# Cross-attention and FFN on one core: gate steps, start-up banks and first weight conversions placed anew

**Trace summary.** One profiled execution on the slowest core, in us unless ns is written; L12 is line 12 of the kernel. 1 busy time (PEld: TensorE's weight loads), 2 busy tenths in 40 slices (PEclk: granted clock), 3 DMA queues, 4 the chain that ended last, 5 costly groups with the idle time before them and its releaser, 6 DMA issues.

```text
span 1789.1 us, 37126 instructions
## 1 busy us (share of the span) xinstructions
PE 1694.3 (95%) x13668; PEld 1273.2 (71%) x13668; DVE 1358.2 (76%) x2993; ACT 1192.0 (67%) x2072; POOL 1143.2 (64%) x994
## 2 busy tenths in 40 slices
PE   6769899999999999999999999999999999999998
PEld 4546676777767777776767777777777767777776
DVE  3577987878887787887778788777878777788754
ACT  4566767667666666767676676767667677666654
POOL 1348776667657666665766666676676766666654
PEclk7779999999999999999999999999999999999999
DMA  4433231221222122131212213122221312212110
GB/s 139 147 102 125 83 119 42 72 84 48 90 60 79 59 84 80 34 107 60 78 60 84 80 36 106 55 79 64 73 82 43 106 48 66 72 50 70 42 47 24
DMA packets 100052, 133.10 MB, mean 74 GB/s; under 512 B 11440, under 2 KB 44272, under 8 KB 99872
## 3 DMA queue, kind: packets, MB, share of 16 engines
q1 hardware_dynamic: 96000, 130.06, 23.4%
q10 hardware_dynamic: 3872, 0.68, 0.2%
HBM read 97.14 MB, written 33.55 MB: 73 GB/s over the span
## 4 chain that ended last, share of the span: by engine, by line
PE 74%; DVE 9%; ACT 5%; POOL 4%; issue 3%; DVEq 3%; ACTq 1%; POOLq 0%
PE zpsum L989 31%; PE ypsum L974 24%; PE bank L1151 4%; PE bank L1135 3%; PE bank L1121 2%; PE bank L1107 2%; PE bank L1079 2%; PE bank L1046 2%; POOL ybuf L443 2%; POOL ylo L426 2%; PE bank L1070 1%; PE bank L1024 1%; DVE dmat L767 1%; PE bank L1030 1%; DVE gate_e L903 1%
## 5 line engine op out<-in xcount | busy, mean ns | idle before, releaser
L426 POOL TENSOR_TENSOR ylo<-ybuf,yhi 128x512 fp32r<-128x512 f32 x256 | 329.2, 1286 | 302.8 <-ACT yhi L546 302.2
L974 PE MATMUL ypsum<-hhi,w 128*128 128x512 f32 x1024 | 447.3, 437 | 32.8 <-DVE ybuf L747 13.7
L443 POOL TENSOR_TENSOR ybuf<-ybuf,vhalf 128x512 f32<-128x512 f32 x256 | 358.2, 1399 | 74.5 <-DVE vhalf L747 73.2
L989 PE MATMUL zpsum<-w2h,yhi 128*128 128x512 f32 x1024 | 401.8, 392 | 3.7 <-POOL ylo L426 3.5
L974 PE MATMUL ypsum<-hlo,w 128*128 128x512 f32 x1024 | 402.7, 393 | 0.0
L989 PE MATMUL zpsum<-w2l,yhi 128*128 128x512 f32 x1024 | 402.1, 393 | 0.0
L989 PE MATMUL zpsum<-w2h,ylo 128*128 128x512 f32 x1024 | 400.5, 391 | 0.0
L532 ACT ACTIVATE ybuf<-ypsum,b1c,s1c 128x512 f32<-128x512 f32 x256 | 198.1, 774 | 258.2 <-PE ypsum L974 172.7
L747 DVE SCALAR_TENSOR_TENSOR ybuf<-ypsum,s1c,ybuf 128x512 f32<-128x512 f32 x256 | 190.9, 746 | 142.4 <-PE ypsum L974 84.2
L974 PEld LDWEIGHTS ypsum<-hhi,w 128*128 128x128 f32 x1024 | 191.9, 187 | 136.7 <-issue 40.6
L747 DVE SCALAR_TENSOR_TENSOR vhalf<-ypsum,s1c,vhalf 128x512 f32<-128x512 f32 x256 | 191.2, 747 | 82.9 <-PE ypsum L974 78.2
(11 more groups left out here) (161 smaller groups left out, 2653.5 us busy)
## 6 DMA issues: line engine op xcount, KB each, us to landing
vaug<-in_ctx_dram SPq DMA_DIRECT2D x64, 256.0 KB, 3.7
xres<-in_x_dram SPq DMA_DIRECT2D x64, 256.0 KB, 2.7
resid_scratch<-xres SPq DMA_DIRECT2D x64, 256.0 KB, 2.1
rin<-resid_scratch SPq DMA_DIRECT2D x64, 256.0 KB, 4.5
out_dram<-rin SPq DMA_DIRECT2D x64, 256.0 KB, 3.3
xin<-in_x_dram SPq DMA_DIRECT2D x60, 256.0 KB, 2.8
cin<-in_ctx_dram SPq DMA_DIRECT2D x60, 256.0 KB, 2.7
early_x<-in_L_ffn_fc_q_dram SPq DMA_DIRECT2D x16, 256.0 KB, 3.9
```

Source lines behind the costliest of these rows:

```text
L426: pool.tensor_tensor(ylo[:, (u - 1) % YD, :], ybuf[:, (u - 1) % 2, :], yhi[:, (u - 1) % YD, :].bitcast(F32), ALU.subtract).then_inc(ylo_re ...
L443: pool.tensor_tensor(ybuf[:, u % 2, :], ybuf[:, u % 2, :], vhalf[:, :], ALU.add).then_inc(v_ready, 1)
L974: last = pe.matmul(ypsum[k % 2][:, :], w1[:, k, j * P:(j + 1) * P], ht[:, n % 2, k, :], start=ht is hhi, stop=ht is hlo)
L989: last = pe.matmul(zpsum[m][:, :], yt, wt[:, j, :], start=j == 0 and wt is w2h and yt.tensor is yhi[:, 0, :].tensor, stop=j == NJ - 1 and ...
```

**Starting point.**

| | before |
|---|---|
| median of 3 runs | 1790.64 us (1790.53 to 1791.07) |
| the profiled execution's own time | 1790.91 us |
| its span in the profile | 1789.1 us |
| TensorE busy | 1694.3 us, 95% |
| VectorE busy | 1358.2 us, 76% |
| ScalarE busy | 1192.0 us, 67% |
| GpSimd busy | 1143.2 us, 64% |
| mean granted TensorE clock | 0.982 |

**Computes.**

```python
def _mlstm_cell(q, k, v, igate_w, igate_b, fgate_w, fgate_b, ln_scale):
    ifg = jnp.concatenate([q, k, v], axis=-1)
    ig = (ifg @ igate_w.T + igate_b).T
    fg = (ifg @ fgate_w.T + fgate_b).T
    log_f = jax.nn.log_sigmoid(fg)
    cs = jnp.cumsum(log_f, axis=1)
    log_D = jnp.where(mask, cs[:, :, None] - cs[:, None, :], -jnp.inf) + ig[:, None, :]
    max_log_D = jnp.max(log_D, axis=-1, keepdims=True)
    C = jnp.einsum('hsd,htd->hst', qh, kh) / np.sqrt(DH) * jnp.exp(log_D - max_log_D)
    normalizer = jnp.maximum(jnp.abs(C.sum(axis=-1, keepdims=True)), jnp.exp(-max_log_D))
    h = jnp.einsum('hst,htd->hsd', C / (normalizer + EPS), vh)
    return layernorm(h) * ln_scale

def _dequant(q, scales, g):
    return ((q - 128.0).reshape(K // g, g, N) * scales[:, None, :]).reshape(K, N)

x = x + mlstm(layernorm(x), ctx, ctx)
h = layernorm(x) * gamma + beta
y = silu(h @ dequant(fc1) + b1)
out = x + 0.5 * (y @ dequant(fc2) + b2)
```

**Patch.** The positions of the start-up steps, of the gate steps and of several steps of a chunk are changed. In a batch's gates the running maximum and what hangs on it move from position 13 of slot -1 to slot 0, and one step of the split (side_b) is cut in two. ScalarE issues a one-element Exp ahead of the wait of the first attention exponential behind a batch's logarithm. At the start a one-element Ln stands at the head of ScalarE, constants are loaded from SyncE's queue instead of ScalarE's, the transposes of the first chunks (T_OWN of them) write into the FFN's two ypsum banks, and the first chunks' decay arguments and scores (S_OWN of them) into two zpsum banks, each with its own short list of waits. The fc1 weights' conversions by ScalarE go to every fourth position instead of four in one slot; the shift's matmuls use one zpsum bank. The matmuls themselves and their number are unchanged, and LAGP, the position of the FFN's first unit, stays 92.

```diff
@@ -25,42 +25,42 @@
 
 STAGE = {
 
-    "T": (-4, 0), "h": (1, 3), "upd": (1, 6), "hT": (2, 6), "inter": (0, 9), "arg": (0, 11), "score": (0, 13),
-
-    "T_act": (-4, 1), "qn_act": (-5, 13), "exp": (0, 11), "hn": (2, 0), "r": (1, 15), "hhi": (2, 6),
-
-    "hlo": (2, 7), "hint": (0, 9), "weigh": (0, 14), "hout": (1, 4), "state": (1, 6), "h_stats": (1, 5),
-    "hs": (1, 8), "x1": (1, 11), "o_stats": (1, 11), "coef": (1, 13), "x_stats": (-5, 8), "q_norm": (-5, 12),
-
-    "norm": (1, 4), "b2": (2, 0), "h_rstd": (1, 8), "rstd": (1, 11), "kg": (1, 0), "decay": (0, 7), "mask": (0, 11),
-
-    "x_in": (-5, 0), "c_in": (-5, 4), "v_in": (0, 11), "x_res": (1, 3), "res": (1, 14),
+    "T": (-4, 0), "h": (1, 3), "upd": (1, 5), "hT": (2, 6), "inter": (0, 9), "arg": (0, 11), "score": (0, 13),
+
+    "T_act": (-4, 1), "qn_act": (-5, 14), "exp": (0, 11), "hn": (2, 3), "r": (1, 14), "hhi": (2, 6),
+
+    "hlo": (2, 7), "hint": (0, 10), "weigh": (0, 14), "hout": (1, 4), "state": (1, 6), "h_stats": (1, 6),
+    "hs": (1, 8), "x1": (1, 10), "o_stats": (1, 11), "coef": (1, 13), "x_stats": (-5, 11), "q_norm": (-5, 12),
+
+    "norm": (1, 4), "b2": (2, 1), "h_rstd": (1, 9), "rstd": (1, 11), "kg": (1, 0), "decay": (0, 9), "mask": (0, 11),
+
+    "x_in": (-6, 13), "c_in": (-5, 5), "v_in": (0, 12), "x_res": (1, 4), "res": (1, 13),
 }
 
 GATE = {
     "G1": (-1, 2), "G1_act": (-1, 2), "G2": (-1, 8), "G2_act": (-1, 9), "lf": (-1, 10), "cum": (-1, 11),
-    "gmax": (-1, 13), "nm": (-1, 13), "side_a": (-1, 14), "side_b": (0, 0), "side_c": (0, 1), "exps": (0, 1),
-    "fl": (0, 3), "rside": (0, 6), "ET": (0, 7), "fac": (0, 7),
+    "gmax": (0, 0), "nm": (-1, 15), "side_a": (0, 0), "side_b": (0, 1), "side_b2": (0, 2), "side_c": (0, 4),
+    "exps": (0, 1), "fl": (0, 3), "rside": (0, 6), "ET": (0, 7), "fac": (0, 7),
 }
 
 FIRST = {
-    "h": 16, "upd": 18, "hT": 36, "inter": 8, "arg": 6, "score": 12, "exp": 9, "hn": 33, "r": 31, "hhi": 37,
-    "hlo": 39, "hint": 17, "weigh": 10, "hout": 18, "state": 22, "h_stats": 22, "hs": 24, "x1": 25, "o_stats": 25,
-    "coef": 29, "norm": 23, "h_rstd": 23, "kg": 17, "decay": 4, "mask": 9, "v_in": 4, "x_res": 16, "res": 28,
+    "h": 16, "upd": 18, "hT": 36, "inter": 10, "arg": 8, "score": 8, "exp": 12, "hn": 29, "r": 31, "hhi": 37,
+    "hlo": 39, "hint": 22, "weigh": 15, "hout": 18, "state": 19, "h_stats": 21, "hs": 24, "x1": 24, "o_stats": 24,
+    "coef": 27, "norm": 21, "h_rstd": 21, "kg": 17, "decay": 15, "mask": 12, "v_in": 9, "x_res": 17, "res": 32,
     "b2": 32,
 }
 FIRST_GATE = {
-    "G1": -13, "G1_act": -10, "G2": -10, "G2_act": -9, "lf": -5, "cum": -4, "gmax": -2, "nm": -4, "side_a": -1,
-    "side_b": -1, "side_c": 3, "exps": 2, "fl": 2, "rside": 6, "ET": 5, "fac": 3,
+    "G1": -13, "G1_act": -10, "G2": -10, "G2_act": -7, "lf": -4, "cum": -2, "gmax": -2, "nm": -2, "side_a": -2,
+    "side_b": -2, "side_b2": -2, "side_c": 1, "exps": 4, "fl": 4, "rside": 7, "ET": 5, "fac": 4,
 }
 FIRSTS = 4
 
 
-W1_SLOT, W2_POS, SHIFT_POS = 1, 75, 3
+W1_SLOT, W2_POS, SHIFT_POS = 1, 77, 2
 W2_STEP = 5
 WARM = 16
 
-BIAS_AT, HALVES_AT = (-2, 14), (0, 0)
...
         ypsum = [pb("ypsum0"), pb("ypsum1")]
-        zpsum = [pb(f"zpsum{m}") for m in range(SIDE)]
-
-        l_const, l_gw, l_bias, l_s1c, l_b1 = sem("l_const"), sem("l_gw"), sem("l_bias"), sem("l_s1c"), sem("l_b1")
...
+
+        T_OWN = sum(place("T", t) < LAGP for t in range(NS))
+        S_OWN = sum(place("score", c) < LAGP + LAG2 - 8 for c in range(NS))
+
+        def turn_banks(t):
+            return (ypsum[0], ypsum[1]) if t < T_OWN else (bankA, bankB)
+
+        def score_banks(c):
+            return zall[:, 0:2, :] if c < S_OWN else bank[:, :, :]
+
+        def shared(stage, s, pos, at):
+
+            n = past(stage, s, pos, at)
+            return n if n > (T_OWN if stage == "T" else S_OWN) else 0
+
         def gates_past(step, s, pos, at):
             return sum(before(gate_place(step, n), step, POS * s + pos, at) for n in range(NB))
...
+
+        back_to_exp = {min(c for c in range(NS) if place("exp", c) >= gate_place("G2_act", n)) for n in range(NB)}
 
         slots = range(-4, (LAGP + 4 * NU + LAG2 + 4) // POS + 1)
...
 
         def w1_due(s, pos):
 
-            i = KT * (s - W1_SLOT) + (pos - 4) // 2
-            return (i,) if pos in (4, 6, 8, 10) and 0 <= i < NJ else ()
+            i, k = divmod(POS * (s - W1_SLOT) + pos - 1, POS // KT)
+            return (i,) if k == 0 and 0 <= i < NJ else ()
 
...
 
-            q, at = divmod(POS * (s - W1_SLOT) + pos - 10 - SHIFT_POS - after, POS)
+            q, at = divmod(POS * (s - W1_SLOT) + pos - 13 - SHIFT_POS - after, POS)
             return q if at == 0 and 0 <= q < KT else -1
...
+
+            sp.dma_start(s1raw, s1.rearrange("k (j p) -> (k j) p", p=P)).then_inc(l_s1c, 16)
+            for q, gb in enumerate((igate_b, fgate_b)):
+                sp.dma_start(gbraw[:, q, :],
+                             gb.rearrange("(o h) -> o h", o=1).broadcast_to([P, NH])).then_inc(l_gb, 16)
+            sp.dma_start(lnsc[:, :], ln_scale.rearrange("(o d) -> o d", o=1).broadcast_to([P, D])).then_inc(l_const, 16)
+            sp.dma_start(b2h[:, :], b2.rearrange("(o d) -> o d", o=1).broadcast_to([P, D])).then_inc(l_const, 16)
+            sp.dma_start(gcol[:, :], gamma.rearrange("(k p) -> p k", p=P), allow_slow_non_contiguous=True).then_inc(l_bias, 16)
+            sp.dma_start(bcol[:, :], beta.rearrange("(k p) -> p k", p=P), allow_slow_non_contiguous=True).then_inc(l_bias, 16)
...
-            act.dma_start(s1raw, s1.rearrange("k (j p) -> (k j) p", p=P)).then_inc(l_s1c, 16)
-            for q, gb in enumerate((igate_b, fgate_b)):
-                act.dma_start(gbraw[:, q, :],
...
-            act.dma_start(b1c[:, :], b1.rearrange("(k p) -> p k", p=P), allow_slow_non_contiguous=True).then_inc(l_b1, 16)
+
+            act.wait_ge(c_ready, 1)
+            act.activation(small[:, 7:8], neghalf[:, 0:1], ACT.Ln, scale=-2.0)
+
+            def q_norm(t):
+                wait(act, s_["qn_shift"], t + 1)
+                act.activation(x_of(t), x_of(t), ACT.Identity, bias=xnm[:, 0:1], scale=xnm[:, 1:2]
+                               ).then_inc(s_["qn_ready"], 1)
+
+            q_norm(0)
             act.wait_ge(c_gwT, 1)
             act.activation(wg[:, 0:KT, 0:2 * NH], bankA[:, 0:KT * 2 * NH].rearrange("p (k h) -> p k h", h=2 * NH),
                            ACT.Copy, scale=8.0).then_inc(c_gcopy, 1)
             act.activation(wg[:, KT:2 * KT, 0:2 * NH],
...
                     if c >= 0:
+                        if c in back_to_exp:
+
+                            act.activation(small[:, 7:8], neghalf[:, 0:1], ACT.Exp)
 
                         wait(act, s_["arg_psum"], c + 1)
                         wait(act, s_["h_psum"], c)
-                        act.activation(dmat[:, :, :, :].rearrange("p e r t -> p e (r t)"), bank[:, :, :], ACT.Relu,
+                        act.activation(dmat[:, :, :, :].rearrange("p e r t -> p e (r t)"), score_banks(c), ACT.Relu,
                                        scale=-1.0).then_inc(s_["d_raw"], 1)
                         act.wait_ge(s_["d_raw"], c + 1)
...
-                        act.activation(ybuf[:, q % 2, :], zpsum[q][:, :], ACT.Copy).then_inc(sh_evac, 1)
+                        act.activation(ybuf[:, q % 2, :], zpsum[2][:, :], ACT.Copy).then_inc(sh_evac, 1)
...
+                            act.wait_ge(c_s1T, 1)
+                            act.activation(s1c[:, :], bankB[:, 0:KT * NJ], ACT.Copy).then_inc(c_gcopy, 1)
                     n = gate_due("G2_act", s, pos)
...
             dve.wait_ge(c_ident, 1)
             idt = ident[:, :]
+            dve.tensor_copy(w2h[:, NJ - 1, :].rearrange("p (k t) -> p k t", t=P),
...
-            dve.tensor_copy(w2h[:, NJ - 1, :].rearrange("p (k t) -> p k t", t=P),
-                            idt.unsqueeze(1).broadcast_to([P, KT, P])).then_inc(c_warm, 1)
...
                               ALU.add).then_inc(c_wg, 1)
-            q_norm(0)
 
             def gate_bias():
-                dve.wait_ge(l_const, 64)
-                dve.tensor_scalar(b2h[:, :], b2h[:, :], 0.5, None, ALU.mult)
...
@@ -706,6 +734,11 @@
                 dve.drain()
                 dve.tensor_scalar(bcol3[:, 2:3], bcol3[:, 1:2], -1.0, None, ALU.mult)
                 dve.drain().then_inc(c_bias, 1)
...
                 bt = vhalf[:, 0:KT * KT].rearrange("p (j k) -> p j k", k=KT)
                 dve.wait_ge(sh_turned, q + 1)
                 if q == 0:
                     dve.wait_ge(l_b1, 16)
+                    dve.wait_ge(c_gcopy, 3)
                 dve.tensor_reduce(bt, turned[:, :, :, :, 0], AX.X, ALU.add)
...
+                    n = gate_due("side_b2", s, pos)
+                    if n >= 0:
                         dve.drain()
                         dve.scalar_tensor_tensor(out=g_x.bitcast(F32R), in0=g_hi, scalar=m_loneg, in1=g_x,
                                                  op0=ALU.mult, op1=ALU.add)
@@ -933,6 +969,7 @@
...
```

(134 more changed lines are left out.)

15 lines of the change are left out of this document (6 added, 9 removed).

**Outcome.** The edit saved 1.8% of the run time.

| | before | changed |
|---|---|---|
| median | 1790.83 us | 1758.74 us (1757.11 to 1759.56) |
| ratio to before, 95% interval | | 0.982 [0.9803, 0.9837] |
| the profiled execution: own time, span | | 1757.11 us, 1755.4 us |
| first fc1 matmul starts | 129.30 us | 120.28 us |
| first fc2 bank of the first batch taken out | 255.7 us | 243.3 us |

The change saves 32 us. A batch is followed here by the moment at which VectorE takes out its first fc2 bank. In the traces the last batch gets there 33.7 us earlier; 12.4 of them are there when the first batch does, and 1783.8 - 255.7 against 1750.1 - 243.3, or 21.3 us, come from the batches behind it.

The account below looks back on a forecast made before the run. TensorE was taken to bound the kernel, leaving only its idle time and the start-up to win. 1790.6 - 24 (batches) - 16 (start) = 1750.6, said as 1752 us, 8 times in 10 between 1730 and 1774.

Parts of the forecast that it names:

- 24 us in the batches: Steady part: about 1.6 us regained at the gates of each of some 15 batches, about 24 us in all.
- 16 at the start: Start-up before fc1's first evacuation: earlier copies, separate banks, moved steps and less low clock together give 16 us.
- TensorE's idle time is the bound: Whole kernel: TensorE is busy 1694.3 of 1789.1 us, so only its idle time and the start-up can be won.
- about 2.3 us of it a batch: Ahead of fc1 in the steady part: TensorE idles 30.4 us over 13 batches' gates, about 2.3 us each.
- About 1.6 us a batch come back: At each batch's gates: about 1.6 of the 2.3 us of TensorE idle time would be regained.
- the gate steps moved on VectorE and the Exp table loaded ahead of a wait: At the gates: spread steps, a cut split and an early Exp table free due evacuations, about 1.6 us a batch.
- 4 by the freed queue: Head of the start: eight DMAs issued on SyncE instead of ScalarE bring the first copies some 4 us earlier.
- 12 by banks of their own, moved steps and the clock: Start: transposes and scores no longer wait for each other; with moved steps and less low clock, 12 us.
- Less time at the low clock: Start, 45 to 60 us: TensorE's clock at 0.50 of full speed would last less; part of the 12 us.
- The strongest way to the other side: Moved gate steps delay other evacuations equally; constants on SyncE start some 5 us later: about 1796 us; slower 0.03.

**Why the prediction was right within its range, and what it had wrong.**

The main cause of the 32 us: the batches behind the first take 104.2 instead of 105.8 us in the middle of the run, because ScalarE and VectorE take out fc1 sooner at each batch's gates. TensorE's idle time ahead of fc1 fell from 30.4 to 16.3 us from 200 to 1700 us. The batches behind the first make 21.3 of the 33.7 us in the traces. With the early Exp, the late gate steps' places and the chunks' places all taken back, a batch took 105.77 us again. The other 12.4 us are gained up to the first batch's first fc2 bank, 8 of them, by the trace of the run without it, by the start's transposes and scores going to the FFN's idle banks.

The prediction said 1752 us (1750.6 by its sum), from 24 us in the batches and 16 at the start; 1758.74 were measured, from 21.3 and 12.4. Both terms were too large, and both have a step that was wrong or left out.

- **TensorE's idle time is the bound, and about 2.3 us of it a batch stand at the gates.** Right: 2.3 us before and 1.05 us after in a batch of the same 881 matmuls. The prediction read its 2.3 us from the waits ahead of fc1 alone; in this batch 0.4 of the 2.3 us stood ahead of the attention's transposes, for dmat.
- **About 1.6 us a batch come back.** Right: 105.8 to 104.2 us, of which 1.3 stand as idle time in the traces and the rest in TensorE's busy time. The product with 15 batches was 24 us and 21.3 were measured, since not all batches gained as much: the last two gained 0.5 us together (the last takes 73.35 us in both).
- **They come back by the gate steps moved on VectorE and the Exp table loaded ahead of a wait.** Both hold, and the table load is the larger. With the gate steps put back alone the kernel took 1764.76 us, 7.6 us lost by the traces; without the early Exp alone 1770.24 us, 12.5 us lost. The load costs 1.28 us before and after the change, 13 times from 200 to 1700 us. What changed is that it runs while ScalarE would stand idle for the decay arguments (0.98 us) instead of behind them; in the batch looked at, ScalarE's next fc1 part came 0.84 us sooner by it. The Trainium skill, "ScalarE: Activation LUTs", section "What ACT_TABLE_LOAD costs", states a load of about 1283 ns and a drain of about 1380 ns besides. The trace agrees with the first; of a drain it shows nothing here, as the next activation starts 1.30 us after the load's start, and by this measurement a switch costs 1.30 us.
- **The moved places of the chunks' own steps had no term in the batches.** This was left out. With them put back alone the kernel took 1777.30 us and a batch 104.6 us; 7.6 us were lost behind the first batch. 4.7 us of TensorE's waits from 200 to 1700 us were then for the attention's state, a wait that neither the kernel before nor the changed one shows there, which suggests that some of the 7.6 are the price of a mixed schedule. The most visible effect of the places is contention: x1, the VectorE addition of the residual (a 128x512 instruction with two inputs in SBUF), took 1406 ns at its old place and 737 ns at the new one, but the FFN's y, with two SBUF inputs too, went from 745 to 967 ns, 17 times a batch. So VectorE's busy time did not fall (83.1 to 84.6 us in the two batches). What both wait for is GpSimd: in the kernel before x1 stands from 928.83 to 930.49 us and GpSimd's ylo, the low part of the FFN's y, from 928.65 to 929.94, and in all 57 cases from 200 to 1700 us x1 started while ylo ran and ended 0.55 us after it. y did the same beside other GpSimd work, 36 of 229 times before and 69 of 236 after. By the Trainium skill, "SBUF — State Buffer", section "SBUF: two separate sides", a VectorE instruction with two SBUF inputs and a GpSimd one that reads SBUF hold one port pair in turn, the later waiting for the whole of the first; the 57 ends agree with that. How much of the 0.4 us a batch hangs on x1 was not isolated.
- **The three parts overlap.** Taken back one by one they lose 7.3 (gate steps), 10.4 (Exp) and 7.6 us (chunks' steps) behind the first batch, 25.3 together; taken back at once 20.0. So their single prices do not add up to the gain. The wait for VectorE's ybuf stayed (12.4 and 12.7 us from 200 to 1700 us).
- **16 us at the start, 4 by the freed queue and 12 by banks of their own, moved steps and the clock.** 12.4 measured. At the head the 4 us were about right, at the far end they were not. ScalarE's first copies came 2.9 us sooner (11.39 instead of 14.25 us), as TensorE's transposes ahead of them waited for the gate weights to land, and with the banks shared again the first transposed chunk was taken out 3.8 us sooner (12.96 instead of 16.76). 4.5 us were left at that chunk's product of scores and decays (45.34 to 40.79 us), but 1.1 at the first fc1 matmul (128.2 against 129.3): the chain of chunks gave the rest back. The own banks are worth 7.9 us at the first fc1 matmul (120.3 against 128.2); without them the whole kernel took 1770.19 us, 11.5 more, where the traced execution took 7.9 more. With all places and the Exp taken back the first unit still started at 120.3 us, so the moved first steps, which the estimate had counted, are worth nothing up to there; they, the later places and the Exp make 4.5 us by the first batch.
- **Less time at the low clock.** It was half of full speed from 45 to 60 us, 1.2 GHz, and is 0.89 in the same stretch after the change. What this is worth was not isolated: the clock there was 0.92 in the run with all places taken back, which has the early first unit, and 0.59 with the banks shared, which has the late one.
- **The strongest way to the other side** was that the moved gate steps hold other evacuations as long, and the constants come later. The first happened in part: TensorE's wait for VectorE's ybuf is 12.7 us, and 9.0 with the gate steps put back. The second did not: TensorE's only wait for a load at the start was 2.8 us for the last of the gate weights, which stayed on ScalarE's queue.

Not settled: which of the moved chunk steps gives the 0.4 us a batch, and what they are worth with the old gate steps and without the Exp, which no run has; why a head start of 4.5 us shrinks to 1.1 with shared banks; and the freed queue alone, without the own banks and the new places.

**To carry to other kernels.**

When an engine runs its queue in order and needs a table switch, put a one-element use of the function ahead of a wait that the engine has anyway: the load costs the same (1.28 us here) and the wait pays for most of it (0.84 us here). In this start-up, a chain through shared banks, a head that came 4.5 us earlier was worth 1.1 us at its end until the banks were parted; look for banks that the main loop does not need yet. A list of places is one schedule: put back in half, it can cost more than put back whole.

**What the runs showed of the hardware.**

- The time of one VectorE instruction with two SBUF inputs doubled (737 to 1406 ns) by its place beside GpSimd's work alone: in the kernel before all 57 started while a GpSimd subtraction of two SBUF tiles ran, and ended 0.55 us after it. Moving it away went with a longer time of another of the kind (745 to 967 ns).
- A table load of 1283 ns was followed by its activation after 1.30 us from its start, with no further gap.
